# Moving parts of a graph layer's pipeline by one unit, and a running sum from POOL to DVE

## The diff under test

In the first part, the twelve gate logits of the next tile move from units 3 to 6 to units 2 to 5. The sigmoid, `mix_in`, `mix_out` and `mix_loop` move from unit 7 to unit 6. `messages` moves from unit 1 to unit 2 and `x_transposes` with `x_hi` from unit 5 to unit 6. `sum_x2` leaves POOL for DVE, at the end of unit 7. At the start, the thirteen loads of late constants go ahead of the first weight loads in SP's queue, and the preparation of the batch-norm constants (`bn_transposes`, `bn_first`, `bn_rsqrt`, `bn_second`) moves up.

```diff
--- before.py
+++ after.py
@@ -283,6 +283,7 @@
                 (1, 2): (11,), (1, 3): (12,), (1, 4): (13,), (1, 5): (14,), (1, 6): (15,)}
         W_LO = {(-1, 2): (0, 1), (-1, 7): (2, 3), (0, 1): (4, 5, 6), (0, 3): (7, 8), (1, 0): (9,), (1, 1): (10,),
                 (1, 2): (11,), (1, 3): (12,), (1, 4): (13,), (1, 5): (14,), (1, 6): (15,)}
+        GATES = {2: (0, 2), 3: (3, 5), 4: (6, 8), 5: (9, 11)}
         for u in range(E):
             W_HI[NQ, u] = W_LO[NQ, u] = (NW + u,)
 
@@ -323,11 +324,6 @@
 
             sp.dma_start(adj_sb[:], adj).then_inc(s_adj_in, 16)
             load_x(0, 0)
-            load_w(0)
-            load_w(1)
-            load_x(1, 1)
-            load_w(2)
-            load_w(3)
             late = [
                 (bn_rows[:, layer, i, :], a.rearrange("e (c p) -> (e c) p", p=P))
                 for layer, arrays in enumerate(((g1, be1, m1, v1, b1), (g2, be2, m2, v2, b2)))
@@ -340,6 +336,11 @@
             assert len(late) == N_LATE
             for dst, src in late:
                 sp.dma_start(dst, src).then_inc(s_late, 16)
+            load_w(0)
+            load_w(1)
+            load_x(1, 1)
+            load_w(2)
+            load_w(3)
 
             def slot(s, par):
                 u0 = (s - 1) * E
@@ -449,22 +450,13 @@
                                         bn_var[:].rearrange("p l c -> p (l c)"), neg_half[:],
                                         ALU.pow).then_inc(s_bnrstd, 1)
 
-            def sum_x2(s):
-
-                pool.wait_ge(s_x2, s + 1)
-                pool.wait_ge(s_acc, s + 1)
-                nc.gpsimd.tensor_tensor(acc[:], acc[:], x2_buf[:].rearrange("p q d -> p (q d)"),
-                                        ALU.add).then_inc(s_acc, 1)
-
             def slot(s, par):
                 if some(s + 1, NQ):
                     rsqrt_x(s + 1, 1 - par)
+                if at(s, -1):
+                    bn_rsqrt()
                 if some(s, NQ):
                     rsqrt_x1(s, par)
-                if at(s, 0):
-                    bn_rsqrt()
-                if some(s, NQ):
-                    sum_x2(s)
 
             slots(pool, slot)
 
@@ -601,7 +593,7 @@
                         relu1(u0 + u, u)
                     if u == 0 and some(s, NQ):
                         copy_mixT(s)
-                    if u == 5 and some(s, NQ):
+                    if u == 6 and some(s, NQ):
                         x_hi(s, par, 0)
                         x_hi(s, par, 1)
                     if u == 3 and at(s, NQ):
@@ -618,7 +610,7 @@
                         norm1(s + 1, 1 - par, u - 2)
                     if u == 4 and some(s, NQ):
                         norm2(s, par)
-                    if u == 7 and some(s + 1, NQ):
+                    if u == 6 and some(s + 1, NQ):
                         sigmoid(s + 1, 1 - par)
                         mix_in(s + 1, 1 - par)
                     for m in weights_due(W_HI, s, u):
@@ -709,15 +701,15 @@
                     ins = nc.vector.bn_aggr(dst[:, q, :], bn6[:, which, q, :])
                 ins.then_inc(s_mv[which], 1)
 
-            def gate_logits(s, par, q):
-
-                dve.wait_ge(s_h, s * 2 + (q // 2 + 1))
-                if q == 0 and some(s - 2):
+            def gate_logits(s, par, first, last):
+
+                dve.wait_ge(s_h, s * 2 + (last // NG // 2 + 1))
+                if first == 0 and some(s - 2):
                     dve.wait_ge(s_gate, s - 1)
-                elif q == 0 and at(s, 0):
+                elif first == 0 and at(s, 0):
                     dve.wait_ge(s_const, 16 * N_CONST)
-                for g in range(NG):
-                    n = q * NG + g
+                for n in range(first, last + 1):
+                    q, g = divmod(n, NG)
                     if some(s - 1) or n >= 2:
                         dve.wait_ge(s_prod, s * (Q * NG) + (n - 1))
                     nc.vector.tensor_tensor_reduce(
@@ -756,6 +748,13 @@
                     x_ring[:, par].rearrange("p q d -> p (q d)"),
                     out_ps.rearrange("p q d -> p (q d)"), 0.0,
                     x_ring[:, par].rearrange("p q d -> p (q d)"), ALU.max, ALU.add).then_inc(s_x1, 1)
+
+            def sum_x2(s):
+
+                dve.wait_ge(s_x2, s + 1)
+                dve.wait_ge(s_acc, s + 1)
+                nc.vector.tensor_tensor(acc[:], acc[:], x2_buf[:].rearrange("p q d -> p (q d)"),
+                                        ALU.add).then_inc(s_acc, 1)
 
             def x_lo(t, par, c):
 
@@ -796,20 +795,22 @@
                         make_x1(s, par)
                         dve.wait_ge(s_x1, s + 1)
                         stats(1, x_ring[:, par], s)
-                    if u in (3, 4, 5, 6) and some(s + 1, NQ):
-                        gate_logits(s + 1, 1 - par, u - 3)
-                    if u == 5 and at(s, 0):
+                    if u in GATES and some(s + 1, NQ):
+                        gate_logits(s + 1, 1 - par, *GATES[u])
+                    if u == 5 and at(s, -1):
+                        bn_first()
+                    if u == 2 and at(s, 0):
                         bn_second()
                     if u == 6 and some(s, NQ):
                         x_lo(s, par, 0)
                         x_lo(s, par, 1)
+                    if u == 7 and some(s, NQ):
+                        sum_x2(s)
                     for m in weights_due(W_LO, s, u):
                         weight_lo(m)
-                    if u == 7 and some(s + 1, NQ):
+                    if u == 6 and some(s + 1, NQ):
                         mix_out(s + 1, 1 - par)
                         mix_loop(s + 1, 1 - par)
-                    if u == 3 and at(s, 0):
-                        bn_first()
                     if at(s, NQ):
                         softmax(u)
 
@@ -1011,11 +1012,11 @@
                         layer1(s - 1, 1 - par, u, u0 + u)
                     if u == 0 and some(s, NQ):
                         mix_transposes(s)
-                    if u == 1 and some(s, NQ):
+                    if u == 2 and some(s, NQ):
                         messages(s, par)
-                    if u == 2 and at(s, 0):
+                    if u == 0 and at(s, -1):
                         bn_transposes()
-                    if u == 5 and some(s, NQ):
+                    if u == 6 and some(s, NQ):
                         if at(s, 0):
                             pe.wait_ge(s_setup, 4)
                         x_transposes(s, 0)
```

## What the kernel has to compute

```python
def gnn(h, adj, ...):              # h = layernorm(x); in the sigmoids: h . gate weight (+ bias)
    h_in  = einsum('mn,bnd->bmd', origin * adj, h)
    h_out = einsum('mn,bnd->bmd', origin.T * adj, h)
    return relu((h_in + edge_bias) * sigmoid(in_gate)
                + (h_out + out_edge_bias) * sigmoid(out_gate) + h * sigmoid(loop_gate))

x = x + gnn(layernorm(x), adj, ...)          # x1
x2 = layernorm(x)
w = softmax(mean(x2, axis=0) @ Wr + br)      # needs the sum of x2 over all graphs
h = relu(bn1(x2 @ W1[e] + b1))               # e = 0..7
h = relu(bn2(h @ W2[e] + b2))
out = x + sum_e w[e] * (h @ Wo[e] + bo[e])
```

## Where the time went without the edit

| quantity | value |
|---|---|
| time, median of 3 (lowest to highest) | 2443.61 us (2440.81 to 2444.55) |
| the profiled execution: time, span | 2442.46 us, 2440.7 us |
| PE busy | 2307.6 us (95%) |
| DVE busy | 1669.5 us (68%) |
| ACT busy | 1365.3 us (56%) |
| POOL busy | 308.0 us (13%) |
| share of PE, DVE and ACT in the chain that ended last | 76%, 12%, 4% |
| PE busy within 0 to 60 us | 31.50 us |
| PE busy within 1700 to 2440 us (second part) | 729.89 us |

### Profiler output for the unedited kernel

How to read it: one execution, slowest core, us unless ns; L and a number is a source line. 1 busy time by engine, 2 the same in 40 slices (tenths; PEclk the granted TensorE clock), 3 DMA queues, 4 the chain that set the end, 5 groups by cost and what they waited for, 6 DMA issues and landing times.

```text
span 2440.7 us, 33136 instructions
## 1 busy us (share of the span) xinstructions
PE 2307.6 (95%) x10204; PEld 1858.2 (76%) x10204; DVE 1669.5 (68%) x2858; ACT 1365.3 (56%) x1982; POOL 308.0 (13%) x332
## 2 busy tenths in 40 slices
PE   5999999999999999999999999999999999999998
PEld 4777777777777777777777777777877878878877
DVE  6655555565555555555655555546999999999997
ACT  4666656666666666666666666655443434434443
POOL 3111111111111111111111111100111111111011
PEclk7999999999999999999999999999999999999999
DMA  3222222222222222222222222235666766766665
GB/s 112 113 100 111 95 97 100 112 107 99 95 103 112 95 111 95 103 103 103 112 95 95 112 99 108 93 115 184 222 230 212 237 219 221 233 216 230 225 222 181
DMA packets 125344, 343.08 MB, mean 141 GB/s; under 512 B 11482, under 2 KB 51586, under 8 KB 125314
## 3 DMA queue, kind: packets, MB, share of 16 engines
q1 hardware_dynamic: 124018, 342.04, 39.5%
q10 hardware_dynamic: 1296, 0.66, 0.1%
HBM read 174.88 MB, written 167.77 MB: 140 GB/s over the span
## 4 chain that ended last, share of the span: by engine, by line
PE 76%; DVE 12%; issue 6%; ACT 4%; DMA 1%; ACTq 0%; POOL 0%; DVEq 0%; SPq 0%; POOLq 0%
PE bank L949 24%; PE bank L942 23%; PE bank L944 23%; DVE h2l L862 4%; PE bank L934 3%; DVE bank L748 2%; DVE mix L733 1%; PE bank L916 1%; ACT h2h L647 1%; DVE mix L741 1%; ACT x_buf L552 1%; ACT mix L571 1%; DMA z2d<-z_scratch 1%; DVE h1h L772 1%; PE bank L926 1%
## 5 line engine op out<-in xcount | busy, mean ns | idle before, releaser
L508 ACT ACTIVATE z<-bank,bn_shift,bn_scale 128x512 f32<-128x512 f32 x1024 | 788.7, 777 | 581.1 <-PE bank L949 578.5
L772 DVE CAST h1h<-z 128x1024 fp32r<-128x1024 f32 x256 | 177.7, 694 | 671.4 <-PE bank L949 669.5
L647 ACT ACTIVATE h2h<-z2d 128x1024 fp32r<-128x1024 f32 x256 | 271.1, 1059 | 394.5 <-PE bank L949 381.3
L942 PE MATMUL bank<-h1h,w_hi 128*128 128x512 f32 x1024 | 417.7, 408 | 0.0
L944 PE MATMUL bank<-h1h,w_lo 128*128 128x512 f32 x1024 | 405.5, 396 | 0.0
L942 PE MATMUL bank<-h2h,w_hi 128*128 128x512 f32 x1024 | 402.8, 393 | 2.6 <-ACT h2h L647 2.6
L942 PE MATMUL bank<-xh,w_hi 128*128 128x512 f32 x1024 | 403.2, 394 | 0.7 <-ACT xh L532 0.7
L944 PE MATMUL bank<-xh,w_lo 128*128 128x512 f32 x1024 | 402.9, 393 | 0.0
L944 PE MATMUL bank<-h2h,w_lo 128*128 128x512 f32 x1024 | 400.1, 391 | 0.0
L862 DVE TENSOR_TENSOR h2l<-z2d,h2h 128x1024 fp32r<-128x1024 f32 x256 | 356.4, 1392 | 54.5 <-ACT h2h L647 54.5
L854 DVE TENSOR_TENSOR z2d<-z2d,w_bcast 128x1024 f32<-128x1024 f32 x256 | 333.9, 1305 | 2.2 <-DMA z2d<-z_scratch 2.1
(11 more groups left out here) (92 smaller groups left out, 1922.5 us busy)
## 6 DMA issues: line engine op xcount, KB each, us to landing
z_scratch<-z SPq DMA_DIRECT2D x256, 512.0 KB, 2.6
z2d<-z_scratch SPq DMA_DIRECT2D x256, 512.0 KB, 4.1
x_ring<-in_x_dram SPq DMA_DIRECT2D x32, 512.0 KB, 4.2
x_scratch<-x_ring SPq DMA_DIRECT2D x32, 512.0 KB, 3.4
x_in<-x_scratch SPq DMA_DIRECT2D x32, 512.0 KB, 5.2
out_dram<-x_in SPq DMA_DIRECT2D x32, 512.0 KB, 4.8
w_raw<-in_L_ffn_W_dram SPq DMA_DIRECT2D x16, 256.0 KB, 2.8
w_raw<-in_L_ffn_Wo_dram SPq DMA_DIRECT2D x8, 256.0 KB, 3.3
```

The source lines that it names most:

```text
L508: return nc.scalar.activation(z, bank[:, b, :], ACT.Relu, bias=bn_shift[:, layer, i:i + 1], scale=bn_scale[:, layer, i:i + 1])
L647: nc.scalar.activation(h2h[:, e % 2, :], z2d[:, e % ZRING, :], ACT.Copy).then_inc(s_h2h, 1)
L772: nc.vector.tensor_copy(h1h[:, par], z1[:, par]).then_inc(s_h1h, 1)
L942: nc.tensor.matmul(dst, w_at(w_hi, n, e, c, h), hi[:, rows], start=(first and c == 0), stop=False)
```

## On the chip

Run time went down by 5.3%.

The changed kernel takes 2313.01 us (median of 4 runs, 2311.3 to 2314.54) against 2442.86 us for the kernel before in the same job. The ratio is 0.9469, 95% interval 0.9452 to 0.9485, so 5.3% faster, or 130 us. The forecast was 2354 us, with a range from 2343 to 2369 us.

The account below looks back on a forecast made before the run. The prediction took PE to bound the kernel where the change acts, so its idle time counts: 2443.6 - 58.4 (mixing matrix) - 29.7 (seeded banks) - 1 (ramp-up) = 2354.5 us, forecast as 2354 us, range 2343 to 2369 us.

Parts of the forecast that it names:

- What bounds the kernel, and which waits go: First part: PE bounds, about 6% idle; its waits for the mixing matrix (58.4 us after ramp-up) and seeded banks (29.7 us) vanish.
- The sum: the step that failed: Whole kernel: 2443.6 us less 58.4, 29.7 and 1 us gives 2354.5 us, each wait counted at its recorded length.
- The sum on VectorE costs nothing: In each slot, summing x2 on DVE adds about 1.25 us, free because that engine is 42% idle.
- Room for what moved: Slot boundary: matrix made a unit (some 6 us) earlier, over 3 us to spare; banks seeded in time, x2's turning not late.
- the fear that the sigmoid and the making of the matrix in the earlier unit would hold up layer 1: Unit 6 gating delays ACT and DVE; layer 1 waits 3.5 us a slot, time about 2464 us; slower given 0.03.
- The ramp-up: At the start, weights load some 7 us later, but DVE's 3.28 us wait and slow 2.32 us operation go: 1 us gained.

## Review

### Why the forecast had the right cause and the wrong size

The main cause of the outcome: TensorE (PE in the profile) bounds the first part of the kernel, and the new order took three waits out of each of its slots. A slot is the round of eight units in which one tile of 512 rows passes through a stage; 30 of them are compared here, from the second to the last. Over these 30 slots TensorE went from 89.5 us of idle time to none. With that, another 34.2 us left its busy time, because a wait costs more than the trace books as idle. Together these are 123.7 of the 131.2 us by which the span fell.

- **What bounds the kernel, and which waits go.** The forecast said that TensorE waits for the mixing matrix and for the seeding of the messages' banks, and that both waits vanish. That was right. With the gates and the mixing matrix put back alone, the wait of 1.95 us a slot was there again and the kernel took 2404.81 us; with the messages put back alone, their wait of 0.97 us a slot was there and it took 2350.32 us. The changed kernel took 2313.01 us.
- **The sum: the step that failed.** The forecast of 2354 us took the cost of the waits to be their recorded length, 58.4 us for the mixing matrix and 29.7 us for the messages, 88.1 us. The 30 slots gave 123.7 us. Three things were missing.
  - The start after a wait. A matmul's record lasts 0.39 us, while in a stream the next starts after 0.23 us, so the first 0.16 us of a wait counts as busy. The instructions right behind it also start a little slower: from the transposes of the mixing matrix to the next matmul it took 0.40 us behind a wait (812.01 to 812.41) and 0.35 us without one (700.16 to 700.51). With single parts put back, busy time rose by 0.23 to 0.25 us for each wait and slot, for the mixing matrix after the clock's share below is taken off. For three waits in 30 slots that makes about 22 us (3 x 0.24 x 30).
  - The clock. Behind the wait for the mixing matrix, 8 times in those slots, the granted clock was 0.50 (1.2 GHz) for 3.41 us, with TensorE idle for about 2 us just before it fell. One such stretch lengthens its slot by some 1.55 us: about 12 us in all. After the change the clock stood at 1.00 through these slots. With the wait put back, 21 stretches came back; with only the shorter wait of the messages put back, none did.
  - The turning of x2, that is the transposing of the normalised rows, for which the sum had no term. Its wait is nearly all hidden in busy time: with it put back alone the kernel took 2321.66 us, 9 us more, of which 2.7 us show as idle time in the slots.
  These three (22, 12 and 2.4 us of idle time at the turning) and the 58.4 and 29 us of idle time of the forecast's two waits, in 30 slots, make 124 us. The parts put back one at a time bear this out: in the 30 slots the gates with the mixing matrix cost 98.3 us, the messages 36.5 us and the turning 9.5 us. That is 144.3 us, 20.6 us more than the 123.7 us, and the 13 more stretches at half clock (21 against 8) make about 20 us of it.
- **The sum on VectorE costs nothing.** Right. It takes 1.22 us there, and with the sum put back on GpSimd alone the time was 2312.95 us.
- **Room for what moved.** Right. The mixing matrix was ready 2.7 us before TensorE took it, a little less than the 3 us forecast, and the fear that the sigmoid and the making of the matrix in the earlier unit would hold up layer 1 did not come true: TensorE was never idle in the 30 slots.
- **The ramp-up.** Forecast at 1 us gained, measured at 2.5 us. The preparation of the batch-norm scale no longer waits 3.28 us, and takes 0.19 us instead of 2.32 us. Of TensorE's own waits there, the 4.5 us for the low halves of x2 are gone and the first one for the mixing matrix fell from 11.6 to 9.9 us, while the one for the normalised rows grew from 6.8 to 9.5 us. The ramp-up was not tried alone, so which of its moves counts is not shown.
- **Behind the slots.** Another 4.9 us fell in the rest of the span, where the forecast had no term. Of this, 3.2 us fell in the last slot, from the transposes of its mixing matrix to those of the running sum (53.23 us before, 50.05 us after). The same causes stood there: a stretch of half clock right behind the wait for the matrix, and one more wait of the messages, of about 1 us. From there to the end the kernel took 808.56 us before and 806.81 us after. The kernels with single parts put back took 805.99 to 809.88 us for it, so no cause is shown for these 1.75 us.

The Trainium skill, on the page "TensorE: Matmul & The Clock Gate", in "Step-by-step: what each phase is for", says that the drain of one matmul overlaps the filling by the next, so that a lone matmul costs more than one in a stream. The trace agrees: the records, whose ends are modelled, last 0.39 us, and the starts in a stream lie 0.23 us apart. The same page, under "Terms", puts the penalty of a throttled clock at the throttled time multiplied by the share of pulses left out. By that rule a stretch of 3.41 us at half clock costs 1.7 us by estimate; the slots here were 1.55 to 1.6 us longer, a little less.

### What to carry to other kernels

When TensorE is the bound, its recorded idle time can understate what its waits cost; here 89.5 us of idle time stood for 123.7 us. Compare the start-to-start time across the wait with that of a stream, and look at the granted clock behind it. A fall of busy time with the number of instructions unchanged points to waits, or a lower clock, hidden in the records. Here a producer moved one unit ahead of its consumer took out the whole wait, as the engines beside the bound had slack, and it did not matter which of them did the running sum.

### What the runs showed of the hardware that was not expected

A wait of about 2 us in a slot of some 50 us, with TensorE busy all around it, was enough for the granted clock to fall to half for 3.41 us. It did so behind 8 waits in 30 slots in the kernel before, and behind 21 in 30 slots with only that wait put back. The waits of 1 us drew it in none of 30 slots when they stood alone. At the start of the second part TensorE waited 1.8 to 2.6 us in all six kernels (before, changed, and four with a part put back), and the clock fell there in four of them: it did not in the changed kernel, with 2.6 us, nor with the gates put back, with 1.8 us, but it did with the sum put back, also with 1.8 us. So the length of a wait alone does not tell whether the clock falls. Why the same wait drew it so much more often in the one kernel than in the other was not settled.
